# The place of the weighted sums' copy among ScalarE's evictions, in a fused attention and expert block

## What was changed

In each step the copy `z_high` goes from before the first pair's eviction to between the first and the second pair's. Nothing is added or removed.

```diff
                     exponentials(g, 2 * u)
-                    if u or not is_first(b):
-                        z_high(q - 1)
-                    if u < QUADS - 1 or not is_last(b):
-                        banks_of = ((0, 1), (1, 0), (1, 0), (0, 1))[u]
-                        for p in range(2):
+                    banks_of = ((0, 1), (1, 0), (1, 0), (0, 1))[u]
+                    for p in range(2):
+                        if u < QUADS - 1 or not is_last(b):
                             queries_keys_out(g + (2 + p), (2 * u + 2 + p) % PAIRS, banks_of[p])
+                        if p == 0 and (u or not is_first(b)):
+                            z_high(q - 1)
                     if is_last(b) and u == QUADS - 1:
                         input_high(act, 0, 0)
                     exponentials(g + 1, 2 * u + 1)
```

## What the kernel has to compute

```python
x: (32, 256, 128)                  # 32 sequences, 256 tokens, 16 heads of 64
h = layernorm(x) * (1 + ca) + sa
normed = h * rsqrt(mean(h * h) + EPS)
q, k, v = split(normed @ W_qkv.T + b_qkv)
scores = where(causal_mask, -inf, einsum("bqhd,bkhd->bhqk", q, k))
attn = softmax(scores, axis=-2)    # over the queries
z = einsum("bhqk,bkhd->bqhd", attn, v)
x = x + ga * (z @ W_o.T + b_o)
x = x + gb * experts(layernorm(x) * (1 + cb) + sb)   # the second stage, not touched
```

## Baseline

| what | value |
|---|---|
| median of 3 runs | 1823.42 us (1822.69 to 1827.49) |
| the profiled execution: its own time | 1823.81 us |
| its span in the trace | 1822.1 us |
| TensorE matmul (PE) busy | 1727.3 us (95%) |
| VectorE (DVE) busy | 1262.3 us (69%) |
| ScalarE (ACT) busy | 1026.5 us (56%) |
| GpSimd (POOL) busy | 328.0 us (18%) |
| PE busy from 400 to 600 us | 187.8 of 200 us |
| ACT busy from 400 to 600 us | 166.0 of 200 us |

### Profiler output for the unedited kernel

How to read it: one execution, slowest core, us unless ns; L and a number is a source line. 1 busy time by engine, 2 the same in 40 slices (tenths; PEclk the granted TensorE clock), 3 DMA queues, 4 the chain that set the end, 5 groups by cost and what they waited for, 6 DMA issues and landing times.

```text
span 1822.1 us, 36127 instructions
## 1 busy us (share of the span) xinstructions
PE 1727.3 (95%) x10356; PEld 1284.5 (70%) x10356; DVE 1262.3 (69%) x4923; ACT 1026.5 (56%) x3227; POOL 328.0 (18%) x483
## 2 busy tenths in 40 slices
PE   6899999999999999999979999999999999999998
PEld 4677777777777777777756666666666666666665
DVE  4566666766766766666667767777777777777764
ACT  4888888888888888888843333233333233333232
POOL 4432322322332322323210000000000000000000
PEclk8999999999999999999989999999999999999999
DMA  8100000000000000000000000000000000000000
GB/s 203 51 7 3 6 6 3 6 5 4 6 3 6 6 3 6 6 3 3 2 1 1 6 7 7 7 0 6 6 6 6 6 1 6 6 6 6 6 1 12
DMA packets 26058, 19.98 MB, mean 11 GB/s; under 512 B 6752, under 2 KB 23296, under 8 KB 25984
## 3 DMA queue, kind: packets, MB, share of 16 engines
q1 hardware_dynamic: 25984, 19.20, 4.0%
HBM read 14.97 MB, written 4.23 MB: 11 GB/s over the span
## 4 chain that ended last, share of the span: by engine, by line
PE 58%; ACT 21%; issue 12%; DVE 7%; POOL 1%; DMA 0%; DVEq 0%; SPq 0%; ACTq 0%; POOLq 0%
PE bank L514 16%; ACT s_sb L1097 12%; PE bank L325 12%; PE bank L327 11%; PE bank L326 11%; PE bank L508 4%; ACT qk_sb L1088 4%; DVE s_sb L1211 3%; ACT qk_sb L1087 3%; ACT zT_hi L1109 2%; PE bank L949 2%; DVE v_sb L1193 1%; DVE bnst L1163 1%; DVE smin L1211 1%; DMA stage<-in_L_attn_W_o_dram 0%
## 5 line engine op out<-in xcount | busy, mean ns | idle before, releaser
L1097 ACT ACTIVATE s_sb<-s_sb,smin 128x256 f32<-128x256 f32 (+1 forms) x1024 | 453.2, 451 | 141.9 <-DVE smin L1211 141.9
L562 ACT ACTIVATE act_sb<-bank 128x512 f32<-128x512 f32 x336 | 200.5, 597 | 547.4 <-PE bank L327 547.3
L325 PE MATMUL bank<-hT_hi,wgu_hi 128*128 128x512 f32 x672 | 380.0, 565 | 5.1 <-DVE x_all L1218 5.1
L594 DVE TENSOR_TENSOR prod_sb<-bank,act_sb 128x512 f32<-128x512 f32 x336 | 231.3, 688 | 170.4 <-PE bank L327 124.1
L514 PE MATMUL bank<-hid,wd 128*128 128x512 f32 x672 | 342.9, 592 | 0.0
L1211 DVE CUSTOM_DVE_ANT_0 s_sb<-bank,causal 128x256 f32<-128x256 f32 (+1 forms) x1024 | 297.3, 353 | 22.6 <-issue 19.7
L327 PE MATMUL bank<-hT_hi,wgu_lo 128*128 128x512 f32 x672 | 267.5, 398 | 0.0
L326 PE MATMUL bank<-hT_lo,wgu_hi 128*128 128x512 f32 x672 | 265.2, 395 | 0.0
L816 POOL TENSOR_TENSOR vn<-v_sb,rz 128x256 f32<-128x256 f32 x256 | 156.7, 613 | 524.1 <-DVE rz L1202 524.1
L604 DVE TENSOR_TENSOR hid<-bank,prod_sb 128x512 f32<-128x512 f32 x320 | 220.0, 687 | 44.3 <-PE bank L514 34.3
L964 PE MATMUL bank<-s_sb,vn 128*64 128x256 f32 (+1 forms) x2048 | 203.2, 337 | 12.3 <-POOL vn L816 9.8
(11 more groups left out here) (164 smaller groups left out, 2638.2 us busy)
## 6 DMA issues: line engine op xcount, KB each, us to landing
mod_bc<-mod_rows SPq DMA_DIRECT2D x32, 128.0 KB, 2.9
out_dram<-x_all SPq DMA_DIRECT2D x16, 256.0 KB, 2.3
stage<-in_L_attn_W_qkv_dram SPq DMA_DIRECT2D x1, 1536.0 KB, 7.8
stage<-in_L_attn_W_o_dram SPq DMA_DIRECT2D x1, 512.0 KB, 8.8
s_sb<-in_L_wmod_dram SPq DMA_DIRECT2D x1, 384.0 KB, 3.0
x_all<-in_L_attn_x_dram SPq DMA_DIRECT2D x1, 256.0 KB, 3.3
stage<-L_ffn_anchor_w_gate_dram SPq DMA_DIRECT2D x1, 256.0 KB, 7.9
stage<-n_L_ffn_anchor_w_up_dram SPq DMA_DIRECT2D x1, 256.0 KB, 8.4
```

What stands on the lines that cost most here:

```text
L325: pe.matmul(dst, lhs_hi, rhs_hi, start=start, stop=False)
L562: act.activation(act_sb[:, q], pG[q][:], ACT.Silu).then_inc(silu_done, 1)
L594: dve.tensor_tensor(prod_sb[:, q], pU[q][:], act_sb[:, q], ALU.mult).then_inc(au_done, 1)
L1097: ins = act.activation(s_sb[:, n, cols], s_sb[:, n, cols], ACT.Exp, bias=smin[:, n, k:k + 1], scale=-1.0, accum_out=zsum[:, j % 4, k, h:h ...
```

## Forecast, written ahead of the run

It took the attention stage to be bound by a chain of waits through TensorE (busy 187.7 of each 200 us) and ScalarE. Losses of 1.8 us a sequence times 32, some 57 us, taken as 54, gave 1877 us, range 1855 to 1892.

## On the chip

Change in run time: +3.3%.

| what | before | after |
|---|---|---|
| median | 1823.06 us (1821.41 to 1827.49, 4 runs) | 1883.53 us (1881.58 to 1883.97, 4 runs) |
| ratio, 95% interval | | 1.033 (1.0313 to 1.0346) |
| profiled execution's span | 1822.1 us | 1882.2 us |
| PE busy | 1727.3 us | 1751.0 us |
| ACT busy | 1026.5 us | 1037.4 us |

What follows compares the result with a forecast made beforehand.

Steps and rivals of the forecast that it cites:

- filled a hole: Third step: the old copy ran while ScalarE would otherwise wait until about 528.7 us for the first projection.
- No earlier first pair: Third step: with the new order the first pair's evictions are done near 529.53 us, no earlier than before.
- strongest way to a faster kernel: First pair comes a copy sooner, saving about 1.2 us a sequence, and zT_lo hides: 1785 us; chance of over 0.3% faster 0.03.
- Third step: Copy starts about 1.25 us later, zT_lo ends about 530.7, output projection starts near 530.8: 0.9 us lost.
- First step: In a sequence's first step the output projection slips about 0.35 us.
- Second step: The value rows wait for the second pair, which now comes behind the copy: 0.45 us lost.
- Fourth step: Value rows begin 0.3 us sooner, but the second chunk waits for the second pair: about 0.1 us lost.
- a cut for the steps at the ends: Some 57 us over 32 sequences taken as 54, as a few end steps lack the copy or the pairs.
- 26 us a sequence: Attention stage: 32 sequences of four steps, each sequence about 26 us long.

## Afterwards

### Why the prediction was right

It said 1877 us in a range of 1855 to 1892, and slower; 1883.5 us was measured.

**The main cause.** In its old place ScalarE's copy of the weighted sums, zT_hi, filled a hole. When ScalarE had finished the exponentials ahead of the copy, TensorE needed another 0.49 us in the third step to end the first projection, 0.44 us in the second, 0.25 us (mean) in the first and 0.13 us in the fourth, and the next eviction in ScalarE's order waits for that projection. In the new order ScalarE stands idle there instead (0.43 us in the second, third and fourth steps, 0.15 us on average in the first), and the copy, with what hangs on it, comes after the first pair. TensorE then waits for zT_lo or for the second pair, and a sequence takes 1.89 us more, 60.5 us over 32 sequences. What shows it is the copy made 64 times narrower: in the old order that saved 13 us (1824.4 to 1811.4), in the new one 54 us (1883.5 to 1829.8). With the narrow copy the two orders still differ by 18 us. So of the 60.5 us some 42 are the copy's length, which the old place hid, and some 18 are the later start of the copy, behind the first pair.

**No earlier first pair.** The prediction said that the first pair of queries and keys would not come sooner, since its eviction starts when the projection ends. In the third step the transposes waited 0.29 us for it before and 0.29 us after, in the second 0.22 and 0.22 us. Right. In the other two steps the old copy ended after the projection, and the first pair did come sooner, with 0.17 us less of waiting in the first step and, as the prediction allowed, 0.24 us sooner in the fourth. The prediction's strongest way to a faster kernel, 1785 us, took this for all steps, and fell with it. The Trainium skill, page Perfetto Trace Analysis, section Tensor Engine Instruction, says that ScalarE, VectorE and GpSimd are strict first-in, first-out. The trace agrees: ScalarE waited 0.43 us at the first pair's eviction, while the weighted sums that the next instruction needed had been finished about as TensorE began that projection, 0.95 us before the eviction started (500.96 and 501.91 us in one third step).

**Third step, 0.9 us lost by the prediction.** Measured 0.97 us. The prediction's chain from the late copy over zT_lo (0.69 us) to the output projection is the chain in the trace.

**First step, 0.35 us lost by the prediction.** Measured 0.36 us, the same chain, partly hidden behind the value rows.

**Second step, 0.45 us.** Measured 0.49 us: zT_lo is hidden behind the longer work of this step, and the second pair's delay, one copy, is paid. With the wait for zT_lo taken off the start of the output projection, this step did not shorten; with the new order and the copy narrow, it fell from 7.68 to 7.26 us.

**Fourth step, 0.1 us.** Measured 0.08 us: 0.24 us won at the first pair, 0.16 us at the first projection, 0.48 us lost at the second pair. The 0.16 us were in no term of the prediction. In the old order the projection started 0.10 us after VectorE had made nT_lo, the rounding rest of the next sequence's normalized tokens; in the new one TensorE comes later and nT_lo is there. Without them this step would have lost 0.24 us, so that its term came out so near is in part luck.

**The sum.** The prediction took 54 us, from 1.8 us a sequence and a cut for the steps at the ends. The measured 1.89 us times 32 needs no cut. The cut was the step that missed, though it was small: it made 3 to 4 of the 6.5 us by which the prediction was low; the rest are some hundredths of a microsecond in the third and second steps. The prediction's 26 us a sequence was low too (27.5 us by the steps), but nothing was worked out from it.

**What the prediction left out.** It treated the four steps as if each stood alone. With the new place in the third step only, the kernel took 1843.0 us, 18.6 us more than before and not the 31 us of that step: a later TensorE finds ScalarE caught up in the fourth step, 0.40 us shorter. It also named one route from the late copy to TensorE where there is a second: VectorE's normalization stands behind zT_lo, GpSimd's behind that, and the scaled values behind both. In the new order with the zT_lo wait moved behind the four matmuls that do not need it, the kernel took 1865.7 us, and 0.31 of the 0.93 us won in each sequence came back in the following steps: in the second step as a wait of 0.20 us for the scaled values, in the fourth, as far as the times show, as one for nT_lo.

### What to carry to other kernels

On an engine that works in program order, put first what is ready first: before moving an item behind another, look up when the other's input is ready, and whether the engine would stand idle until then. Price the move by what hangs on each result, and by step: the same half microsecond cost 0.08 us in one step and 0.97 us in another, depending on how much work of the waiting engine lay between. And do not add the steps up as if they were independent; a delay in one can erase a wait in the next.

### What the runs showed of the hardware

- A wait costs TensorE more than its row says. The first 256-column matmul after the wait for zT_lo began at 504.01 us and the next at 504.24 us, 0.23 us apart, where they otherwise follow every 0.12 us. This slow start is there without a wait too, behind matmuls of another kind (529.84 and 530.04 us, behind the transposes of the kernel before). Besides, the matmul ahead of a wait has nothing beside it. Together a new wait cost 0.23 to 0.27 us beyond its recorded length: in the third step 0.70 us were recorded and the step grew by 0.97 us.
- A copy of 8 columns from PSUM took 0.15 to 0.18 us on ScalarE, one of 512 columns 0.57 to 0.60 us. The next instruction started 0.06 and 0.48 us after the copy did, so the narrow copy gave back 0.42 us. The Trainium skill, page VectorE: DVE Perf Modes, section The TRN2 errata, gives ScalarE out of PSUM 172 cycles and one more per element at 1.2 GHz, which is 0.15 and 0.57 us, both estimates by that page; the trace agrees with them to 0.03 us.
